# Reordering the calls of five engine programs and the loads in a two-layer cross-attention kernel

## The chip, the cores and the metric

The kernel runs on the 8 cores of one Trainium2 chip. Each core takes 4 of the 32 sequences (256 tokens, two tiles of 128) and does all of its work alone; nothing passes between cores. The metric is the device time in microseconds of the slowest core. Times inside a trace are microseconds from the start of that core's span.

## The reference

Two layers follow each other. The first, for every token x and its context c:

```
memory_proj = c @ W_mem.T
attn  = softmax(x @ memory_proj.T / sqrt(256))          # 64 x 64 in each sequence
mctx  = attn @ memory_proj
gate  = sigmoid(concat[x, mctx] @ W_gate.T + b_gate)
x     = rmsnorm(x + gate * mctx) * norm_w
```

The second has two experts (v and l); a token's mask bits say which one's result it keeps:

```
qkv  = where(vm, n(x) @ v_qkv, n(x) @ l_qkv)             # n = rmsnorm with weight
x   += where(vm, ctx @ v_dense, ctx @ l_dense)           # ctx: causal self attention, 16 heads of 16, rotary
x   += cross_attention(n(x) @ cq_w, c @ ckv_w) @ cdense_w  # 16 heads of 8
x   += where(vm, mlp_v(n(x)), mlp_l(n(x)))               # silu(gate) * up @ down, inner 688
```

All data are fp32.

## The kernel before

One straight program is written for each engine. No scheduler stands between the source and the chip: an engine carries out its calls in the order in which they are written, waits at each for the semaphores that the call names, and everything behind a waiting call waits too. SyncE (SP) issues all loads in the same way, from one queue.

Most steps are functions of a tile `t` (0 or 1); attention steps also have a kind `k` (0 self, 1 cross) and a half of the heads `c`. For self attention TensorE (PE) runs `qkv_high`, `qkv_low`, `qkv_values`, turns keys and queries (`keys_t`, `queries_t`), and computes `scores`; VectorE (DVE) finds the maxima (`highest`), PE subtracts them (`less_top`), ScalarE (ACT) takes the exponential (`probs`), PE turns the result (`probs_t`), ACT copies it out (`probs_t_out`), PE multiplies by the values (`values`), DVE divides (`context`), PE turns it (`context_t`) and projects it (`dense`), DVE adds it to the residual (`add_dense`). Cross attention is the same, with `cross_input_t`, `cross_q`, `cross_scores`, `cross_context_t`, `cross_dense`, `add_cross`. For the MLP, DVE multiplies the residual by the norm weights (`x3_weigh`), ACT and DVE cut that into a high and a low part (`mi_high`, `mi_low`), PE turns both (`mlp_input_t`), ACT and DVE copy them out (`mi_high_out`, `mi_low_out`); then PE does three column parts `gate_up(t, j)`, ACT and DVE the activation (`tanh_part`, `mlp`), PE turns it (`turn_h`) and does `down`.

Weights come in 15 chunks: 0 to 3 qkv, 4 dense, 5 to 10 gate and up (two for each part `j`), 11 to 14 down. Each lands in one of 5 stage buffers (chunk n in buffer n % 5). Before PE uses a chunk it is split: ACT (or DVE) rounds it into a high part, `split_chunk` (or `split_hi`), and DVE or GpSimd (POOL) takes the low part as the difference, `split_lo`. The load of the next chunk into the buffer waits for that `split_lo`:

```python
def load_chunk(n):
    if n >= RING:
        sp.wait_ge(w_lo_r[n % RING], turn(n - RING))
    sp.dma_start(stage[...], src).then_inc(raw_in[n % RING], 16)

def split_lo(n):                       # POOL; DVE has the same
    pool.wait_ge(w_hi_r[n % RING], turn(n))
    pool.tensor_tensor(lo, stage[...], f32(hi), ALU.subtract).then_inc(w_lo_r[n % RING], 1)
```

Products of an all-zero tile `idle` stand between the steps of PE (`first_warm`, `warm_start`, `warm_gate`, `warm_probs`, `warm_norm`); their results are not used.

Of the kernel before, what the change touches and what calls it, by code (L numbers as in the profile page):

```python
# [49 lines left out]
def build_program(nc, a, out):  # L50
    with ExitStack() as ctx:
# [207 lines left out]
        def _(sp):  # L259
# [34 lines left out]
        def _(act):  # L294
# [232 lines left out]
            split_chunk(9)
            split_chunk(6)
            ctx_t_out(1)
            squares_x2(0)  # L530
            x2_t_out(0)
            ck_blocks()
            cq_out(0)
            split_chunk(8)
            squares_x2(1)
            x2_t_out(1)
            probs(0, 1, 0)
            cq_out(1)
            probs(0, 1, 1)
            probs_t_out(0, 1, 0)  # L540
            probs_t_out(0, 1, 1)
            probs(1, 1, 0)
            probs(1, 1, 1)
            cctx_t_out(0)
# [3 lines left out]
            mi_high(0)  # L548
            cctx_t_out(1)
            mi_high_out(0)  # L550
            squares_x3(1)
            mi_high(1)
            split_chunk(14)
            mi_high_out(1)
            split_chunk(13)
            tanh_part(0, 0)
            tanh_part(0, 1)
            split_chunk(12)
            tanh_part(0, 2)
            split_chunk(11)  # L560
            tanh_part(1, 0)
            split_h(0, 0)
            tanh_part(1, 1)
            split_h(0, 1)
            split_h(0, 2)
            split_h(1, 0)
            tanh_part(1, 2)
# [4 lines left out]
        def _(dve):  # L572
# [214 lines left out]

            idle_zeros()
            fixed_columns()
            softmax0_and_picks()  # L790
            bias_low()
            positions()
            split_hi(0)
            split_lo(0)
            fuse(0)
            fuse(1)
            split_lo(1)
            split_hi(3)
            split_lo(2)
            split_lo(3)  # L800
            weigh(0)
            split_ft(0)
            weigh(1)
            split_ft(1)
            rotary(0, 1)
            rotary(0, 0)
            k_out(0)
            ones_in_blocks()
# [128 lines left out]
        def _(pe):  # L937
# [21 lines left out]
            def warm_start():  # L959
                idle_product(H(0))  # L960
# [537 lines left out]
```

## Time and profile before

| what | value |
|---|---|
| time, median of 3 runs | 85.05 us (84.99 to 85.28) |
| time of the profiled execution | 85.09 us |
| its span, slowest core (core 7) | 83.3 us |
| spans of the cores | 81.8 to 83.3 us |
| what lies around the span | 85.09 - 83.3 = 1.8 us |
| TensorE busy | 76.2 us, 92% of the span |
| ACT, DVE, POOL busy | 58%, 52%, 37% |

The time of a run is a little more than the span of its slowest core, so what shortens that core's span shortens the time. An engine's busy share is no limit by itself: PE's 92% includes the tails of its pipelined products, and what counts is which engine the next step waits for.

### The profile page before, as it was taken

How to read it: one execution, taken by the hardware profiler on the slowest of the kernel's cores; microseconds unless marked ns; L12 is line 12 of the kernel's file. 1: busy time of each engine (PE TensorE's matmuls, PEld its weight loads, DVE VectorE, ACT ScalarE, POOL GpSimd, SP SyncE). 2: the span in 40 equal slices, each digit the busy share in tenths (PEclk: the TensorE clock that was granted, in tenths of full speed). 3: DMA queues.
4: the chain of work that ended last, by engine and by line, in shares of the span. 5: the costliest groups of instructions: out<-in, count | busy, mean ns of one | idle time of the engine just before them, and what ended most of it. 6: DMA issues, size and time to landing. Idle time of an engine off the chain costs nothing.

```text
span 83.3 us, 1634 instructions; the slowest of 8 cores (81.8 to 83.3 us)
## 1 busy us (share of the span) xinstructions
PE 76.2 (92%) x615; PEld 62.0 (74%) x615; DVE 43.7 (52%) x118; ACT 48.4 (58%) x117; POOL 31.2 (37%) x36
## 2 busy tenths in 40 slices
PE   4979999999999979999969999888999999999960
PEld 4968864787979658788827687647898878887950
DVE  2000695999898944346772625492493046603720
ACT  6005949796389999988997588444566306103000
POOL 4600000004422999607309901993609920000000
PEclk9999999999999999999999999999999999999999
DMA  0888981490893039700280000006400000000011
GB/s 3 267 185 253 279 320 44 122 366 16 230 401 140 0 74 347 181 4 0 67 309 10 0 0 0 8 0 222 155 0 0 0 0 0 8 0 0 12 51 63
DMA packets 3321, 8.61 MB, mean 103 GB/s; under 512 B 369, under 2 KB 882, under 8 KB 3314
## 3 DMA queue, kind: packets, MB, share of 16 engines
q1 hardware_dynamic: 3314, 8.52, 32.1%
q8 instruction: 5, 0.08, 0.4%
q14 instruction: 2, 0.02, 0.1%
HBM read 8.25 MB, written 0.26 MB: 102 GB/s over the span
## 4 chain that ended last, share of the span: by engine, by line
PE 71%; ACT 11%; DVE 6%; DMA 5%; issue 3%; DVEq 0%
PE ps L939 61%; PE ps L1175 6%; DMA xw<-in_xw 5%; ACT vblk L296 3%; ACT ckblk L296 2%; DVE f L749 2%; PE ps L1270 1%; PE ps L1029 1%; DVE res L595 1%; ACT dense_hi L296 1%; ACT v_tok L296 1%; ACT q_t L296 1%; DVE top L707 1%; ACT sm L428 1%; DVE t_lo L761 1%
## 5 line engine op out<-in xcount | busy, mean ns | idle before, releaser
L859 POOL TENSOR_TENSOR gu_lo<-stage,gu_hi 128x1024 fp32r<-128x1024 f32 (+1 forms) x6 | 12.8, 2138 | 6.4 <-ACT gu_hi L296 6.4
L863 POOL TENSOR_TENSOR rms<-mean_sq,minus_half 128x1 f32<-128x1 f32 x6 | 3.6, 596 | 17.7 <-ACT sm L311 10.8
L939 PE MATMUL ps<-gu_hi,t_hi 128*128 128x512 f32 (+1 forms) x24 | 9.2, 383 | 0.0
L939 PE MATMUL ps<-gu_lo,t_hi 128*128 128x512 f32 (+1 forms) x24 | 8.9, 371 | 0.0
L939 PE MATMUL ps<-idle 128*128 128x256 f32 x31 | 7.0, 362 | 1.2 <-DVE idle L598 1.2
L859 POOL TENSOR_TENSOR down_lo<-stage,down_hi 128x1024 fp32r<-128x1024 f32 (+1 forms) x3 | 6.1, 2034 | 4.0 <-ACT down_hi L296 4.0
L707 DVE TENSOR_REDUCE top<-ps 128x8 fp32r<-128x512 f32 x8 | 5.2, 686 | 3.6 <-PE ps L939 3.6
L471 ACT ACTIVATE h<-ps,norm_half 128x256 f32<-128x256 f32 (+1 forms) x6 | 2.7, 452 | 7.4 <-PE ps L939 7.4
L939 PEld LDWEIGHTS ps<-idle 128*128 128x128 f32 x31 | 5.7, 251 | 1.4 <-DVE idle L598 1.2
L939 PE MATMUL ps<-gu_hi,t_lo 128*128 128x512 f32 (+1 forms) x24 | 6.1, 377 | 0.6 <-DVE t_lo L761 0.6
L592 DVE TENSOR_TENSOR h_lo<-ps,h_hi 128x256 fp32r<-128x256 f32 x6 | 2.4, 424 | 7.8 <-ACT h_hi L296 7.7
L939 PE MATMUL ps<-down_hi,h_hi 128*128 128x256 f32 (+1 forms) x18 | 5.8, 324 | 0.0
L939 PE MATMUL ps<-down_hi,h_lo 128*128 128x256 f32 (+1 forms) x18 | 5.7, 319 | 0.0
L296 ACT ACTIVATE gu_hi<-stage 128x1024 fp32r<-128x1024 f32 (+1 forms) x6 | 5.6, 960 | 0.0
L939 PE MATMUL ps<-qkv_hi,t_hi 128*128 128x512 f32 (+1 forms) x16 | 5.5, 347 | 0.0
L939 PEld LDWEIGHTS ps<-gu_hi,t_lo 128*128 128x128 f32 x24 | 4.3, 188 | 1.7 <-DVE t_lo L761 1.0
L939 PE MATMUL ps<-qkv_lo,t_hi 128*128 128x512 f32 (+1 forms) x16 | 5.4, 338 | 0.0
L1175 PE MATMUL ps<-ident,sm 128*128 128x128 f32 x32 | 5.1, 283 | 0.1
L296 ACT ACTIVATE sm<-ps 128x512 f32<-128x512 f32 x8 | 4.7, 598 | 0.9 <-PE ps L1175 0.8
L939 PEld LDWEIGHTS ps<-gu_hi,t_hi 128*128 128x128 f32 x24 | 4.5, 188 | 0.9 <-ACT t_hi L296 0.3
L939 PEld LDWEIGHTS ps<-gu_lo,t_hi 128*128 128x128 f32 x24 | 4.5, 188 | 0.6
L939 PE MATMUL ps<-down_lo,h_hi 128*128 128x256 f32 (+1 forms) x15 | 4.8, 318 | 0.0
(183 smaller groups left out, 186.1 us busy)
## 6 DMA issues: line engine op xcount, KB each, us to landing
stage<-in_w_gu SPq DMA_DIRECT2D x4, 512.0 KB, 5.2
stage<-in_w_qkv SPq DMA_DIRECT2D x4, 384.0 KB, 8.3
stage<-in_w_down SPq DMA_DIRECT2D x2, 512.0 KB, 4.2
stage<-in_w_gu SPq DMA_DIRECT2D x2, 352.0 KB, 3.6
stage<-in_w_dense SPq DMA_DIRECT2D x1, 512.0 KB, 5.4
w_late<-in_w_late SPq DMA_DIRECT2D x1, 512.0 KB, 6.7
xw<-in_xw SPq DMA_DIRECT2D x1, 384.0 KB, 4.2
gxf<-in_gxf SPq DMA_DIRECT2D x1, 313.0 KB, 5.6
```

Source lines behind the costliest of these rows:

```text
L296: return act.activation(out_, in_, ACT.Copy, scale=scale)
L428: act.activation(sm[:, t, c, :].rearrange("p (j n) -> p j n", j=2), half_banks(t, c), ACT.Exp, scale=float(HD) ** -0.5 if k == 0 else rms[ ...
L471: act.activation(h_part(t, j), ps[:, part_bank(t, j), 0:PARTS[j]], ACT.Tanh, scale=norm_half[:, t:t + 1]).then_inc(th_r, 1)
L592: return dve.tensor_tensor(out_, full, f32(hi_part), ALU.subtract)
L595: return dve.scalar_tensor_tensor(out=out_, in0=in0, scalar=factor, in1=in1, op0=ALU.mult, op1=ALU.add)
L707: dve.tensor_reduce(top[:, t, c, :].rearrange("p (j g) -> p j g", j=2), half_banks(t, c).rearrange("p j (g s) -> p j g s", s=S), AX_X, ALU ...
L749: dve.tensor_tensor(f[:, t, 0:D], res[:, t, 0:D], ln_mlp, ALU.mult).then_inc(mi_r, 1)
L761: dve.tensor_copy(t_lo[:, :, :, tile(t)], ps[:, H(t), :].rearrange("p (k e n) -> p k e n", k=KD, e=E)).then_inc(mit_lo_r, 1)
L859: pool.tensor_tensor(lo, stage[0:rows, n % RING, 0:cols], f32(hi), ALU.subtract).then_inc(w_lo_r[n % RING], 1)
L863: pool.tensor_tensor(rms[:, n, t:t + 1], mean_sq[:, n, t:t + 1], minus_half[:, :], ALU.pow).then_inc(rms_r[n], 1)
L939: return pe.matmul(o, lhs, rhs, start=start, stop=stop, skip_group_check=True)
L1175: last = pe.transpose(ps[:, SC(t, c), i * P:(i + 1) * P], sm[:, t, c, i * P:(i + 1) * P], ident[:, :])
```

## The change

Every call of before is there again, once; none is added or taken away, and no size is changed. Only their order differs, in all five programs and in the loads. The loads: the context `c_t` goes ahead of `xw` (w_mem and x), qkv chunk 2 ahead of 0 and 1, and chunks 7, `w_late` and 4 ahead of 5. Between the first idle products and the landing of `xw`, PE now turns the context (`ctx_tok`), and `gm_product` stands ahead of `scores0`. Tile 0 of self attention runs further ahead of tile 1. POOL does the split of the dense chunk first, and among the gate and up chunks 8 first, then 9, 7, 5, 6.

```diff
             # SP
+            sp.dma_start(c_t[:, :], a["c_t"]).then_inc(c_in, 16)
             sp.dma_start(xw[:, :], a["xw"]).then_inc(xw_in, 16)
-            sp.dma_start(c_t[:, :], a["c_t"]).then_inc(c_in, 16)
...
+            load_chunk(2)
             load_chunk(0)
             load_chunk(1)
-            load_chunk(2)
             load_chunk(3)
             sp.dma_start(norm0[:, :], a["norm0"]).then_inc(norm0_in, 16)
-            load_chunk(5)
-            load_chunk(4)
             load_chunk(7)
             sp.dma_start(w_late[:, :], a["w_late"]).then_inc(late_in, 16)
-            load_chunk(6)
-            load_chunk(10)
+            load_chunk(4)
+            load_chunk(5)
             load_chunk(8)
             load_chunk(9)
+            load_chunk(6)
             load_chunk(14)
             load_chunk(12)
+            load_chunk(10)
...
             # ACT
             exp0()
+            split_chunk(2)
+            p0_t_out()
             gm_out()
...
+            x2_t_out(0)
+            split_chunk(8)
+            cq_out(0)
+            ctx_t_out(1)
             split_chunk(9)
+            squares_x2(0)
             split_chunk(6)
...
             # POOL
-            split_lo(5)
+            split_lo(4)
+            root(0, 0)
             cross_q_weights()
             root(0, 1)
-            split_lo(4)
+            split_lo(8)
+            root(2, 0)
+            split_lo(9)
             split_lo(7)
-            split_lo(9)
-            root(2, 0)
             root(2, 1)
-            split_lo(10)
+            split_lo(5)
             split_lo(6)
             root(3, 0)
             mlp_factors(0)
-            split_lo(8)
+            split_lo(10)
+            split_lo(11)
             root(3, 1)
...
             # PE
             first_warm(12)
+            ctx_tok()
+            warm_start()
+            warm_start()
+            warm_start()
+            wmt()
+            q0_product()
+            gm_product()
+            scores0()
...
+            mlp_input_t(0)
             cross_context_t(1)
-            mlp_input_t(0)
+            gate_up(0, 0)
             cross_dense(1)
-            gate_up(0, 0)
+            gate_up(0, 1)
             mlp_input_t(1)
```

Two places show how rows move. First POOL, from the end of its small set-up work on. `gu_lo` rows are the splits of gate and up chunks (704 columns: chunks 9 and 10), `dense_lo` that of chunk 4, `rms` rows are calls of `root`. Before:

```order
L859 TENSOR_TENSOR gu_lo<-stage,gu_hi 128x1024
L906 TENSOR_TENSOR w_late<-w_late,gxf 128x128 x2
L863 TENSOR_TENSOR rms<-mean_sq,minus_half 128x1
L859 TENSOR_TENSOR dense_lo<-stage,dense_hi 128x1024
L859 TENSOR_TENSOR gu_lo<-stage,gu_hi 128x1024
L859 TENSOR_TENSOR gu_lo<-stage,gu_hi 128x704
L863 TENSOR_TENSOR rms<-mean_sq,minus_half 128x1 x2
L859 TENSOR_TENSOR gu_lo<-stage,gu_hi 128x704
L859 TENSOR_TENSOR gu_lo<-stage,gu_hi 128x1024
L863 TENSOR_TENSOR rms<-mean_sq,minus_half 128x1
```

The same stretch of POOL's program now:

```order
L859 TENSOR_TENSOR dense_lo<-stage,dense_hi 128x1024
L863 TENSOR_TENSOR rms<-mean_sq,minus_half 128x1
L906 TENSOR_TENSOR w_late<-w_late,gxf 128x128 x2
L863 TENSOR_TENSOR rms<-mean_sq,minus_half 128x1
L859 TENSOR_TENSOR gu_lo<-stage,gu_hi 128x1024
L863 TENSOR_TENSOR rms<-mean_sq,minus_half 128x1
L859 TENSOR_TENSOR gu_lo<-stage,gu_hi 128x704
L859 TENSOR_TENSOR gu_lo<-stage,gu_hi 128x1024
L863 TENSOR_TENSOR rms<-mean_sq,minus_half 128x1
L859 TENSOR_TENSOR gu_lo<-stage,gu_hi 128x1024 x2
L863 TENSOR_TENSOR rms<-mean_sq,minus_half 128x1
```

Before, the first two gate and up rows are chunks 5 and 7; now the first is chunk 8, then come 9, 7, 5, 6, the last two in one row, and `root(3, 0)` behind them.

Second DVE, from the cross attention's last divisions to the first activation of the MLP. `res<-ps,res` is `add_cross`, `f<-res,w_late` is `x3_weigh`, `mi_lo` is `mi_low`, `inv` with `cctx_n` is `context(t, 1)`, `t_lo` is `mi_low_out`. Before:

```order
L753 TENSOR_TENSOR res<-ps,res 128x256
L749 TENSOR_TENSOR f<-res,w_late 128x256
L715 RECIPROCAL inv<-ps 128x16
L719 TENSOR_TENSOR cctx_n<-ps,inv 128x8x8 x2
L592 TENSOR_TENSOR mi_lo<-f,mi_hi 128x256
L753 TENSOR_TENSOR res<-ps,res 128x256
L749 TENSOR_TENSOR f<-res,w_late 128x256
L761 CAST t_lo<-ps 128x4x128
```

Now:

```order
L753 TENSOR_TENSOR res<-ps,res 128x256
L749 TENSOR_TENSOR f<-res,w_late 128x256
L592 TENSOR_TENSOR mi_lo<-f,mi_hi 128x256
L715 RECIPROCAL inv<-ps 128x16
L719 TENSOR_TENSOR cctx_n<-ps,inv 128x8x8 x2
L761 CAST t_lo<-ps 128x4x128
L753 TENSOR_TENSOR res<-ps,res 128x256
L749 TENSOR_TENSOR f<-res,w_late 128x256
```

`mi_low(0)` has moved ahead of `context(1, 1)`, and `mi_low_out(0)` ahead of `add_cross(1)` and `x3_weigh(1)`.

## Rows read from the trace of the kernel before

**Rows 1.** The page, part 1: busy time (share of the span) and instructions of each engine.

```profile
PE 76.2 (92%) x615; PEld 62.0 (74%) x615; DVE 43.7 (52%) x118; ACT 48.4 (58%) x117; POOL 31.2 (37%) x36
```

**Rows 2.** Timeline of PE at the start: start, duration, [idle before <- releaser].

```profile
5.02 1.11 PE L1029 MATMUL ps<-ident,xw 128*128 128x128 f32 x4 [0.49 <-DMA xw<-in_xw]
...
7.91 0.38 PE L1022 MATMUL ps<-ident,c_t 128*128 128x128 f32 x2
...
11.06 0.30 PE L1055 MATMUL ps<-ident,p 128*128 128x128 f32 x1
```

**Rows 3.** Loads: issue on SP's queue; size and us from issue to landing.

```profile
1.16 0.42 SPq L267 DMA_DIRECT2D c_t<-in_c_t  x1
...
c_t<-in_c_t SPq DMA_DIRECT2D x1, 128.0 KB, 4.2
...
2.95 0.43 SPq L264 DMA_DIRECT2D stage<-in_w_qkv  x1
...
stage<-in_w_qkv SPq DMA_DIRECT2D x1, 384.0 KB, 7.3
```

**Rows 4.** Timeline of PE in self attention.

```profile
28.09 0.44 PE L1129 MATMUL ps<-ident,sm 128*128 128x128 f32 x2 [0.18 <-ACT v_tok L296]
...
29.81 0.50 PE L939 MATMUL ps<-causal_r,ident_r 128*128 128x256 f32 x2 [0.60 <-ACT q_t L296]
...
36.16 0.66 PE L939 MATMUL ps<-vblk,sm 128*64 128x34 f32 x16
36.79 0.47 PE L939 MATMUL ps<-dense_hi,ctx_hi 128*128 128x512 f32 x1
...
38.49 0.38 PE L1201 MATMUL ps<-ident,ctx_n 128*128 128x128 f32 x2
...
39.59 0.42 PE L1219 MATMUL ps<-ident,res 128*128 128x128 f32 x2
```

**Rows 5.** Timeline of ACT: copies, one split of a gate and up chunk, `mi_high(0)`.

```profile
11.39 0.28 ACT L296 ACTIVATE p<-ps 128x128 f32<-128x128 f32 x1 [0.48 <-PE ps L1055]
...
40.04 0.39 ACT L296 ACTIVATE x_t<-ps 128x256 f32<-128x256 f32 x1
...
42.05 1.05 ACT L296 ACTIVATE gu_hi<-stage 128x1024 fp32r<-128x1024 f32 x1
...
51.63 0.42 ACT L296 ACTIVATE mi_hi<-f 128x256 fp32r<-128x256 f32 x1
```

**Rows 6.** Timeline of POOL: three of its rows in cross attention and MLP.

```profile
38.09 1.70 POOL L859 TENSOR_TENSOR gu_lo<-stage,gu_hi 128x704 fp32r<-128x704 f32 x1 [3.31 <-ACT gu_hi L296]
...
43.58 0.55 POOL L863 TENSOR_TENSOR rms<-mean_sq,minus_half 128x1 f32<-128x1 f32 x1 [2.88 <-ACT kblk L311]
...
53.13 2.39 POOL L859 TENSOR_TENSOR gu_lo<-stage,gu_hi 128x1024 fp32r<-128x1024 f32 x1
```

**Rows 7.** Timeline of DVE between cross attention and MLP.

```profile
51.17 0.43 DVE L749 TENSOR_TENSOR f<-res,w_late 128x256 f32<-128x256 f32 x1
51.76 0.26 DVE L715 RECIPROCAL inv<-ps 128x16 f32<-128x16 f32 x1 [0.17 <-PE ps L939]
52.05 0.36 DVE L719 TENSOR_TENSOR cctx_n<-ps,inv 128x64 f32<-128x64 f32 x2
52.32 0.41 DVE L592 TENSOR_TENSOR mi_lo<-f,mi_hi 128x256 fp32r<-128x256 f32 x1
...
54.35 1.44 DVE L749 TENSOR_TENSOR f<-res,w_late 128x256 f32<-128x256 f32 x1
```

**Rows 8.** Timeline of PE from `cross_dense(1)` to the end of `gate_up(0, 0)`.

```profile
53.16 0.70 PE L939 MATMUL ps<-w_late,cctx_t 128*128 128x256 f32 x2
53.72 0.50 PE L939 MATMUL ps<-gu_hi,t_hi 128*128 128x512 f32 x1
...
56.45 1.20 PE L939 MATMUL ps<-gu_hi,t_lo 128*128 128x512 f32 x4 [0.61 <-DVE t_lo L761]
57.49 0.40 PE L939 MATMUL ps<-diag,mi_hi 128*128 128x256 f32 x2
```

More of the change, by code:

```diff
@@ L548, in _ @@
             mi_high(0)
+            mi_high_out(0)
+            split_chunk(10)
+            split_chunk(12)
             cctx_t_out(1)
-            mi_high_out(0)
+            tanh_part(0, 0)
+            mi_high(1)
+            tanh_part(0, 1)
             squares_x3(1)
-            mi_high(1)
+            mi_high_out(1)
+            split_h(0, 0)
+            tanh_part(0, 2)
+            split_chunk(13)
             split_chunk(14)
[L554 to L559, printed above, removed]
             split_chunk(11)
+            split_h(0, 1)
             tanh_part(1, 0)
-            split_h(0, 0)
-            tanh_part(1, 1)
-            split_h(0, 1)
             split_h(0, 2)
             split_h(1, 0)
+            tanh_part(1, 1)
             tanh_part(1, 2)
@@ L1309, in _ @@
             x_tok(0)
-            x_tok(1)
-            wmt()
-            q0_product()
             warm_start()
             warm_start()
-            warm_start()
-            warm_start()
-            warm_start()
-            ctx_tok()
-            scores0()
-            gm_product()
+            x_tok(1)
             gate_x(0, 0)
+            gate_x(1, 0)
             gate_x(0, 1)
-            gate_x(1, 0)
             probs0_t()
             gate_x(1, 1)
+            gate_bias(1)
             attend0()
-            gate_bias(1)
             gate_bias(0)
@@ L1344, in _ @@
             qkv_values(0)
+            qkv_high(1, 0)
             qkv_high(1, 1)
             keys_t(0)
+            queries_t(0)
             qkv_low(1)
-            queries_t(0)
             mask(0)
+            scores(0)
             qkv_values(1)
-            scores(0)
+            less_top(0, 0, 0)
+            less_top(0, 0, 1)
             keys_t(1)
+            probs_t(0, 0, 0)
             queries_t(1)
             mask(1)
-            less_top(0, 0, 0)
+            probs_t(0, 0, 1)
             scores(1)
-            less_top(0, 0, 1)
-            probs_t(0, 0, 0)
+            values(0, 0, 0)
+            values(0, 0, 1)
             less_top(1, 0, 0)
-            probs_t(0, 0, 1)
+            ctx_kv()
+            context_t(0)
             less_top(1, 0, 1)
-            values(0, 0, 0)
             probs_t(1, 0, 0)
-            values(0, 0, 1)
+            dense(0)
             probs_t(1, 0, 1)
-            values(1, 0, 0)
-            context_t(0)
-            values(1, 0, 1)
-            dense(0)
             warm_probs(1, 0)
             warm_probs(1, 0)
+            values(1, 0, 0)
+            cross_input_t(0)
+            values(1, 0, 1)
+            cross_q(0)
             context_t(1)
-            ctx_kv()
-            cross_input_t(0)
+            cross_scores(0)
             dense(1)
-            cross_q(0)
-            cross_scores(0)
+            less_top(0, 1, 0)
+            less_top(0, 1, 1)
             cross_input_t(1)
-            less_top(0, 1, 0)
+            probs_t(0, 1, 0)
+            probs_t(0, 1, 1)
             cross_q(1)
-            less_top(0, 1, 1)
-            probs_t(0, 1, 0)
+            values(0, 1, 0)
             cross_scores(1)
-            probs_t(0, 1, 1)
-            values(0, 1, 0)
+            warm_probs(0, 1)
+            values(0, 1, 1)
             less_top(1, 1, 0)
-            values(0, 1, 1)
             less_top(1, 1, 1)
+            cross_context_t(0)
             warm_norm()
             probs_t(1, 1, 0)
+            cross_dense(0)
+            probs_t(1, 1, 1)
             warm_norm()
-            cross_context_t(0)
-            probs_t(1, 1, 1)
-            cross_dense(0)
             values(1, 1, 0)
```

103 lines of the change are left out of this document (45 added, 58 removed).

## The prediction

> **What bounds the kernel now.** I read the page's busy shares first, then the timeline of each engine on the slowest core, looking at what ends each gap. PE is busy for 76.2 of 83.3 us [rows 1]: a new order can only take out gaps of PE, or move work into them. Between its first product and the end of the MLP the larger ones are 0.49 at the first load [rows 2], 0.18 and 0.60 in self attention, on copies of ACT [rows 4], and 0.61 in `gate_up(0, 0)`, on DVE's copy of the low part [rows 8]; three more in cross attention bring the sum to about 3.0. From 57.49 [rows 8] to the end PE runs without a gap, so the MLP's tail moves as a block with the moment at which `gate_up(0, 0)` is done. The prediction is about that moment.
>
> One row explains the gap of 0.61. `x3_weigh`, res times weights, takes 0.43 for tile 0 and 1.44 for tile 1 [rows 7]. Same form, same operands; in the second case POOL is in a 1024-column `split_lo` from 53.13 to 55.52 [rows 6], and the DVE row ends at 55.79, 0.27 behind it. So a DVE operation that reads two SBUF tensors is held until POOL's large split ends. `mi_low`, of the same kind, takes its normal 0.41 beside POOL's small work [rows 7].
>
> **The start.** `c_t` now lands first and `xw` second. `c_t`, issued second at 1.16, took 4.2 [rows 3], to 5.36; `xw` landed shortly before PE's 5.02 [rows 2]. In the second place `xw` lands between 4.98 (bytes decide) and 5.4 (the place in the queue decides). In return `ctx_tok`, about 0.3 from 7.91 on [rows 2], moves ahead of that landing, together with one idle product of 0.12, and the four turns of x, 0.9 from 5.02 while PE was still slow [rows 2], move to a time when PE is faster and each such pair takes about 0.3. `probs0_t` before stands at 11.06 [rows 2]; it moves by 0 to -0.5. Its copy by ACT (11.39, [rows 5]) now has `split_chunk(2)` ahead, whose load takes the place of the one issued at 2.95 and landed after 7.3 [rows 3], 10.25; with 0.84 for the split ACT is free at 11.1. So no more than 0.3 is gained there; behind it `gate_bias(1)` stands ahead of `attend0` and fills what is left. I take -0.25 for everything that follows, bounds 0 and -0.5. `gm_product` ahead of `scores0` costs nothing on this core: its load, third in the queue as before, lands at 5.8, before PE comes to it.
>
> **Self attention.** Count what PE has to do before `cross_input_t(0)`, which stands at 39.59 [rows 4]. All of it is still ahead of that call, except `values(1, 0, 1)` (36.16 to 36.79, 0.63) and `context_t(1)` (0.22 from 38.49), which now come behind. The gaps of 0.18 and 0.60 [rows 4] go too, because ACT's splits of chunks 5, 4 and 7 no longer stand directly ahead of the second copies, and PE has tile 0's `less_top` and `probs_t` to do meanwhile; one or two new waits of 0.15 for `values_out(1)` and `probs` I count within the bounds. Sum: 0.25 + 0.63 + 0.22 + 0.78 = 1.9, so `cross_input_t(0)` stands at 37.7, and ACT's `x2_t_out(0)` at 38.2 instead of 40.04 [rows 5]. Bounds of this lead: 1.1 (the gaps come back elsewhere) and 2.3.
>
> Tile 1 pays. `add_dense(1)` now stands behind `highest(0, 1, ...)` and `cross_q(1)` behind both `probs_t` of tile 0; by the same count `cross_scores(1)` keeps its time to within 0.2, and with it the softmax chain of tile 1 behind it, up to `values(1, 1, 1)`. The lead lies in what PE does meanwhile, and in tile 0's MLP input.
>
> **POOL, which is late next.** In the new order POOL stands at `split_lo(8)`, which needs ACT's `split_chunk(8)`, and that is written directly behind `x2_t_out(0)`. Chunks 7 and 5 are rounded long before (ACT does them at about 23 and 26) but their low parts are behind chunk 8 in POOL's program: POOL idles for some 8 us. ACT does chunk 8 at 38.5 to 39.45 (before at 42.05, [rows 5]). Then POOL has, without a gap, five splits and two roots: 2.37 (8) + 0.55 + 1.68 (9) + 2.37 (7) + 0.55 + 2.37 (5) + 2.37 (6) = 12.3 by the rows of 2.39, 1.70 and 0.55 [rows 6]. `split_lo(5)` ends at 49.3 and `split_lo(6)` at 51.7. PE needs them in `gate_up(0, 0)`, later than 53: no wait there.
>
> But `x3_weigh(0)` falls into it. Before it ran at 51.17; `cross_dense(0)` now stands ahead of the last `probs_t` (0.5 earlier) and the start gives 0.25, so DVE asks for it at about 50.4, in the middle of `split_lo(6)`. By the row of 1.44 it ends 0.27 behind the split: 51.95, 1.15 later than it could. The Trainium skill, SBUF — State Buffer, section "SBUF: two separate sides", says of the port pair that DVE and GpSimd share that it is a lock held for a whole instruction, the loser waiting and not slowed; this trace agrees, with 1.44 against 0.43. By the letter of that rule the held operation would run in full behind the split, 0.15 later than by the row, and the end would come 0.15 later.
>
> From 51.95: `mi_high(0)` 0.42 [rows 5], `mi_low(0)` 0.41, then `context(1, 1)`, 0.26 + 0.36 [rows 7], as DVE's order has it, then `cross_context_t(1)` on PE, 0.15, and some 0.1 of hops: `gate_up(0, 0)` starts at 53.65, as good as before (53.72, [rows 8]). Two things still differ. `cross_dense(1)`, which stood ahead of it from 53.16 [rows 8], comes behind it, about 0.35. And the gap of 0.61 goes, since `mi_low_out(0)` no longer stands behind `x3_weigh(1)`; with what the last product's tail hides, the gap is 0.76. So `gate_up(0, 0)` and `cross_dense(1)` are done at 57.49 - 0.07 - 0.76 + 0.35 = 57.0. This is **0.5** earlier than 57.49 [rows 8].
>
> **The MLP.** The rest of PE's work is the same and runs on. The late splits have cover: chunk 10's load now waits for `split_lo(5)` (49.3) and lands at about 53, when ACT gets to it; POOL's `split_lo(11)` waits for ACT behind `tanh_part(0, 2)`, near 64.5, and holds `root(3, 1)`, so `tanh_part(1, 0)` comes at 68 instead of 65.71, but `turn_h(1, 0)`, the first to need it, stands at 70.5. `split_lo(12)` ends near 71.5, needed by `down(0)` at 72.3. If that cover of 0.8 were gone, each tenth more would be paid in full. `x3_weigh(1)` at 57.5 finds POOL idle.
>
> **Sum.** The profiled execution took 85.09 for a span of 83.3; minus 0.5 gives 84.6. The median, 85.05, is 0.04 lower: **84.55 us**. Its own range is 84.2 to 84.9: 0.15 by the lock, 0.25 either way for the start and the new waits; a lead outside of that is the business of the rivals.
>
> **The rivals.**
> *Tile 0's input escapes the split.* If DVE asks for `x3_weigh(0)` before 49.3, it runs at the boundary between `split_lo(5)` and `split_lo(6)`, and the 1.15 are not lost. Then `gate_up(0, 0)` starts as soon as `context(1, 1)` allows, near 53.1, and all of the lead counts: 85.05 - 1.2 = 83.85. For it: the margin is only 1.1 us at the end of two long chains. Against it: both chains begin at the same `cross_input_t(0)`.
> *POOL's chain starts late (slower).* Everything hangs on `split_chunk(8)`, which in ACT's program stands behind `ck_blocks`, `residual(1)` and `x2_t_out(0)`. Each tenth that it is later moves `split_lo(6)`, `x3_weigh(0)` and `gate_up(0, 0)` by a tenth. From 0.5 later (a lead of 1.4 instead of 1.9) nothing is left; at a lead of 0.8, the start's gain gone and the gaps back, the time is 85.05 - 0.5 + 1.1 = 85.65. For it: POOL's idle 8 us leave it no reserve. Against it: the lead is a count of PE's rows.
> *The order does nothing.* The gaps taken from one tile come back in the other, as the unmoved `cross_scores(1)` suggests, and the tail starts where it did: 85.05. For it: PE is at 92%. Against it: the gap in `gate_up(0, 0)` has a cause that the new order removes.
>
> **How the numbers follow.** I give the forecast 0.48, the escape 0.24, the late chain 0.16, no change 0.12. A measurement of this kernel can tell 0.3%, 0.26 us, from no change (its runs span 0.29). Faster by more is 0.24 and about four fifths of the forecast, 0.62; within it the rest of the forecast and no change, 0.22; slower 0.16. The range 83.7 to 85.4 holds the forecast, no change, most of the escape and half of the late chain.
>
> **What would show it.** Right: `x3_weigh(0)` at 1 us or more while `x3_weigh(1)` is back at 0.43; POOL idle until `split_chunk(8)` near 39.4, then busy to 51.7; `x2_t_out(0)` near 38.2; no gap inside `gate_up(0, 0)`; `probs0_t` at or a little ahead of 11. Wrong: `x3_weigh(0)` at 0.43 (the escape), `x2_t_out(0)` later than 38.7 (the late chain), or a gap of PE behind 57, above all at `turn_h(1, 0)` or in `down(0)`. On cores where `gate_x`'s and `gm_product`'s loads land late PE may idle near 6; this would count only if such a core became the slowest.

## The result: slower, by a term that was not in the sum

The changed kernel took **86.78 us** against 85.06 for the kernel before in the same session: a ratio of 1.0187, 95% interval 1.0153 to 1.0221. The forecast was 84.55 with a range of 83.7 to 85.4, so it missed on the far side. The profiled execution took 86.72 us, 1.63 more than that of before. Here and below a ratio leaves out the executions in which a whole die was slower at a lower clock, or which lie over 1.5% above the fastest of the same kernel (four of the six of e10, which therefore has none), and the count of cores in the table of runs leaves out one execution of e11 of the first kind.

First the spans of its cores (core, span, mean granted clock of TensorE):

```profile
core 0: 82.4 us, clock 1.000
...
core 2: 82.4 us, clock 1.000
core 3: 83.6 us, clock 1.000
...
core 7: 84.9 us, clock 1.000
```

Core 2 is 0.9 below the slowest span of before (83.3) and core 7 is 1.6 above it. The metric is the slowest of eight, so the question is what happened to core 7 alone. The page's first row still says that PE is the busy engine; compared with [rows 1] its busy time rose by 1.8 us though the work is the same:

```profile
PE 78.0 (92%) x615; PEld 63.6 (75%) x615; DVE 44.0 (52%) x118; ACT 47.5 (56%) x117; POOL 30.5 (36%) x36
```

The start of PE on core 7 (start, duration, engine, line, what, count of rows, and in brackets the idle time before with what ended it), the counterpart of [rows 2]:

```profile
1.36 2.93 PE L939 MATMUL ps<-idle 128*128 128x256 f32 x12 [1.36 <-DVE idle L598]
4.09 0.63 PE L1022 MATMUL ps<-ident,c_t 128*128 128x128 f32 x2
4.37 0.99 PE L939 MATMUL ps<-idle 128*128 128x256 f32 x3
6.42 0.69 PE L1015 MATMUL ps<-ident,xw 128*128 128x128 f32 x2 [1.06 <-DMA xw<-in_xw]
6.90 1.91 PE L939 MATMUL ps<-xw 128*128 128x256 f32 x4
8.61 1.91 PE L939 MATMUL ps<-w_l,xw 128*128 128x256 f32 x4
10.45 0.45 PE L939 MATMUL ps<-c_t,q 128*64 128x64 f32 x8
...
13.15 0.27 PE L1055 MATMUL ps<-ident,p 128*128 128x128 f32 x1
```

and the same on core 0 of the same execution:

```profile
4.37 0.70 PE L939 MATMUL ps<-idle 128*128 128x256 f32 x3
5.79 0.44 PE L1015 MATMUL ps<-ident,xw 128*128 128x128 f32 x2 [0.72 <-DMA xw<-in_xw]
6.07 1.03 PE L939 MATMUL ps<-xw 128*128 128x256 f32 x4
6.93 1.03 PE L939 MATMUL ps<-w_l,xw 128*128 128x256 f32 x4
7.89 0.45 PE L939 MATMUL ps<-c_t,q 128*64 128x64 f32 x8
...
10.59 0.27 PE L1055 MATMUL ps<-ident,p 128*128 128x128 f32 x1
```

Two things are to be seen. PE waits for `xw` on both cores, 1.06 and 0.72. And on core 7 the two products behind the wait, `q0_product` (6.90) and `gm_product` (8.61), take 1.91 for four rows instead of 1.03, and the two rows ahead of them (`wmt`, 6.42) take 0.69 instead of 0.44. From the start of `q0_product` to `scores0` that is 3.55 instead of 1.82. `probs0_t` comes at 13.15 instead of 11.06, **2.09** later. From there to VectorE's last row it took 82.31 - 13.15 = 69.16, before 80.68 - 11.06 = 69.62: the rest of the kernel is 0.46 shorter. The two add up to the whole difference of the profiled executions: 2.09 - 0.46 = 1.63. Of the 2.09, 3.55 - 1.82 = 1.73 is PE's pace.

That rest looks as forecast. ACT (`x2_t_out(0)`, then the split of chunk 8; compare [rows 5]):

```profile
40.37 0.39 ACT L296 ACTIVATE x_t<-ps 128x256 f32<-128x256 f32 x1
40.65 1.05 ACT L296 ACTIVATE gu_hi<-stage 128x1024 fp32r<-128x1024 f32 x1
```

POOL, which stands idle for 8.78 until that split is done, and then goes from split to split (compare [rows 6]):

```profile
41.78 2.39 POOL L859 TENSOR_TENSOR gu_lo<-stage,gu_hi 128x1024 fp32r<-128x1024 f32 x1 [8.78 <-ACT gu_hi L296]
...
49.11 4.67 POOL L859 TENSOR_TENSOR gu_lo<-stage,gu_hi 128x1024 fp32r<-128x1024 f32 x2
```

DVE's `x3_weigh` of tile 0 and of tile 1 (compare [rows 7], where the long one is tile 1's):

```profile
52.39 1.67 DVE L749 TENSOR_TENSOR f<-res,w_late 128x256 f32<-128x256 f32 x1
...
59.76 0.43 DVE L749 TENSOR_TENSOR f<-res,w_late 128x256 f32<-128x256 f32 x1
```

and PE from `mlp_input_t(0)` to `cross_dense(1)` (compare [rows 8]):

```profile
54.57 0.50 PE L939 MATMUL ps<-diag,mi_hi 128*128 128x256 f32 x2 [0.49 <-ACT mi_hi L296]
55.03 0.51 PE L939 MATMUL ps<-diag,mi_lo 128*128 128x256 f32 x2
55.58 0.33 PE L1231 MATMUL ps<-ident,cctx_n 128*128 128x128 f32 x1
55.76 0.50 PE L939 MATMUL ps<-gu_hi,t_hi 128*128 128x512 f32 x1
...
58.67 0.59 PE L939 MATMUL ps<-w_late,cctx_t 128*128 128x256 f32 x2
58.91 0.58 PE L939 MATMUL ps<-gu_hi,t_hi 128*128 128x512 f32 x1
```

`x3_weigh(0)` now takes 1.67 and ends at 54.06, 0.28 behind the end of POOL's pair of splits (49.11 + 4.67 = 53.78). PE waits 0.49 at `mlp_input_t(0)` for the copy that follows it, and there is no gap inside `gate_up(0, 0)`.

In the next two executions of the changed kernel the slowest spans are 84.7 (cores 5 and 7) and 85.0 (core 4), again at a mean granted clock of 1.00. But three other cores there, with spans of 83.5 to 84.5, have a mean of 0.98, which no core of the profiled execution has (0.999 or more). So a second loss was to be looked for.

### The profile page after: what moved, and what is told of

It is laid out like the page before. It is cut to its first block, busy times and chain, and to the rows that moved or that the text cites. A ratio compares the mean times of both kernels' runs of the same rounds, so it can differ in the third digit from the quotient of the medians.

```text
span 84.9 us, 1634 instructions; the slowest of 8 cores (82.4 to 84.9 us)
## 1 busy us (share of the span) xinstructions
PE 78.0 (92%) x615; PEld 63.6 (75%) x615; DVE 44.0 (52%) x118; ACT 47.5 (56%) x117; POOL 30.5 (36%) x36
## 2 busy tenths in 40 slices
DMA packets 3321, 8.61 MB, mean 101 GB/s; under 512 B 369, under 2 KB 882, under 8 KB 3314
## 4 chain that ended last, share of the span: by engine, by line
PE 78%; DVE 9%; DMA 6%; ACT 2%; issue 1%; SPq 0%; DVEq 0%
PE ps L939 68%; DMA xw<-in_xw 6%; PE ps L1175 4%; DVE top L707 2%; DVE f L749 2%; PE ps L1270 1%; DVE res L595 1%; PE ps L1219 1%; DVE cctx_n L719 1%; PE ps L1015 1%; PE ps L1231 1%; PE ps L1201 1%; DVE inv L715 1%; DVE ctx_n L719 1%; ACT sm L428 1%
## 5 line engine op out<-in xcount | busy, mean ns | idle before, releaser
L939 PE MATMUL ps<-idle 128*128 128x256 f32 x31 | 8.7, 399 | 1.4 <-DVE idle L598 1.4
L296 ACT ACTIVATE h_hi<-ps 128x256 fp32r<-128x256 f32 x6 | 2.3, 384 | 9.3 <-PE ps L1270 7.6
L878 POOL TENSOR_SCALAR both<-mean_sq 128x1 f32<-128x1 f32 x2 | 0.5, 266 | 14.7 <-ACT sm L311 14.7
L767 DVE SCALAR_TENSOR_TENSOR h<-h,ps 128x256 f32<-128x256 f32 (+1 forms) x6 | 2.3, 388 | 5.0 <-ACT h L471 5.0
```

The costliest lines, as they stand in the source:

```text
L296: return act.activation(out_, in_, ACT.Copy, scale=scale)
L767: dve.scalar_tensor_tensor(out=x, in0=x, scalar=1.0, in1=bank[:, 0:width], op0=ALU.add, op1=ALU.mult).then_inc(tg_r, 1)
L939: return pe.matmul(o, lhs, rhs, start=start, stop=stop, skip_group_check=True)
```

## The experiments

Theory 1: the load order is the loss, since `xw` lands later and PE stands idle. Theory 2: the order of PE's start is. The clock theory, formed after the first four runs: PE's pace on single cores is, at the start and once more in the MLP, whatever the orders. All times are medians; ratios are to the kernel before on the same chip, with a 95% interval. "Cores at 0.98" counts cores with a mean granted clock under 0.985 over all executions. For e10 the lowest and highest time stand in place of a ratio.

| run | what differs | us | ratio | cores at 0.98 |
|---|---|---|---|---|
| changed kernel | | 86.78 | 1.0187 [1.0153, 1.0221] | 5 of 32 |
| e1 | changed, `xw` first | 86.42 | 1.0143 [1.0122, 1.0164] | 15 of 48 |
| e2 | before, `c_t` first | 87.58 | 1.0244 [1.0213, 1.0275] | 2 of 48 |
| e3 | changed, nine idle products at the start | 86.48 | 1.0161 [1.0141, 1.0182] | 24 of 40 |
| e4 | changed, old start | 87.17 | 1.0211 [1.0185, 1.0238] | 32 of 56 |
| e5 | e3 + four idle products ahead of the MLP | 85.27 | 1.0019 [1.0002, 1.0036] | 0 of 96 |
| e6 | e4 + the same four | 85.65 | 1.0078 [1.0044, 1.0111] | 0 of 80 |
| e7 | e4 + POOL's splits 7, 5 first | 84.75 | 0.9964 [0.9944, 0.9985] | 0 of 88 |
| e8 | before + POOL's split 8 earlier | 84.44 | 0.9908 [0.9876, 0.9940] | 0 of 48 |
| e9 | before, two idle products less | 85.23 | 0.9998 [0.9982, 1.0014] | 0 of 96 |
| e10 | changed + the four of e5 alone | 86.70 | (85.22 to 87.02) | 1 of 48 |
| e11 | e3 + POOL's splits 7, 5 first | 84.59 | 0.9924 [0.9898, 0.9951] | 0 of 48 |
| e12 | head of before, then changed, POOL as e7 | 86.35 | 1.0144 [1.0102, 1.0187] | 2 of 48 |
| e13 | before, four idle products less | 85.22 | 0.9986 [0.9968, 1.0004] | 0 of 96 |
| e14 | e9 + `cross_dense(1)` late | 87.67 | 1.0289 [1.0257, 1.0321] | 15 of 48 |
| e15 | e7 + `split_lo(2)` later | 85.64 | 1.0036 [1.0015, 1.0057] | 1 of 96 |
| e16 | changed, `xw` first with its own order, POOL as e7 | **84.19** | 0.9872 [0.9848, 0.9896] | 0 of 48 |

### Which part of the change: e1 to e4

e1, the changed kernel:
```diff
-sp.dma_start(c_t[:, :], a["c_t"]).then_inc(c_in, 16)
 sp.dma_start(xw[:, :], a["xw"]).then_inc(xw_in, 16)
+sp.dma_start(c_t[:, :], a["c_t"]).then_inc(c_in, 16)
```


> The changed kernel with one edit: xw is loaded first again and c_t second; all programs of the engines stay as changed. Theory 1 (the loss is the load order: xw lands later, TensorE stands idle for it and on some cores stays at the lower clock level through q0 and gm_product): xw lands at 4.0 to 4.9 us, the wait for xw at wmt is gone or is replaced by a shorter one for c_t at ctx_tok (c_t landed 4.2 us after its issue at 1.17 in the kernel before), the slowest core's probs0_t comes at 10.3 to 11.3 instead of 13.15, and the time is 84.3 to 85.3. Theory 2 (the loss is the order on TensorE: gm_product ahead of scores0, x_tok behind, fewer idle products): 86.3 to 87.0 as in the changed kernel.

e2, the kernel before:
```diff
+sp.dma_start(c_t[:, :], a["c_t"]).then_inc(c_in, 16)
 sp.dma_start(xw[:, :], a["xw"]).then_inc(xw_in, 16)
-sp.dma_start(c_t[:, :], a["c_t"]).then_inc(c_in, 16)
```


> The kernel before with one edit: c_t is loaded first and xw second. Theory 1: xw lands 1 to 2 us later, x_tok waits 1 to 2 us for it, and the time rises by 0.8 to 2.5 us, to 85.9 to 87.6. Theory 2: within 0.3 us of the kernel before, since the idle products and the order on TensorE are those of before.

e3, the changed kernel:
```diff
 ctx_tok()
-warm_start()   # x3
+warm_start()   # x9
 wmt()
```


> The changed kernel with one edit: nine idle products instead of three between ctx_tok and wmt, so that TensorE does not stand idle while xw is on its way (3 took 0.70 us at the upper level and 0.99 at the lower one; nine take about 1.1 to 2.2). xw still lands second. If the gap in TensorE's work is what keeps the late core at the lower level through q0 and gm_product (1.91 us each instead of 1.03), the late cores come back to the others: the slowest core's probs0_t at 11 to 12 and a time of 85.0 to 85.9. If the lower level there has nothing to do with the gap: 86.3 to 87.2. If the order on TensorE is the loss: 86.5 or more.

e4, the changed kernel:
```diff
-c_t's load, xw's load
+xw's load, c_t's load
-ctx_tok, 3 warm_start, wmt, q0_product, gm_product, scores0, 2 warm_start, x_tok(0), ...   # PE
+x_tok(0), x_tok(1), wmt, q0_product, 5 warm_start, ctx_tok, scores0, gm_product, ...       # PE
-mask_tables, c_tok_out(0), wmt_out, q0_out, bias_high, c_tok_out(1), exp0, split_chunk(2)  # ACT
+wmt_out, q0_out, mask_tables, c_tok_out(0), bias_high, exp0, gm_out, c_tok_out(1)          # ACT
+split_chunk(2) behind am_out(1)                                                            # ACT
```


> The changed kernel with the whole start of the kernel before: the order of the first two loads, of TensorE up to gate_bias(0), of ScalarE up to am_out(0) and of VectorE up to positions; all behind that as changed, the later loads too. The part of the change behind the start alone is then left. From the two traces it took 69.16 us from probs0_t to VectorE's last row against 69.62: 0.46 less. Theory 1 and 2: 84.4 to 84.8, faster than before by 0.3 to 0.6. Theory 3 (part of the loss sits behind the start, and the two single executions hide it): 85.1 or more.

e2 met Theory 1: moving the one load costs the kernel before 2.4%. There PE waits 0.38 to 2.39 us for `xw`, and on five of eight cores `q0_product` then takes 1.91 or 1.92. But e1 and e4 missed it. With `xw` first the changed kernel gained only 0.36, which lies in the range of Theory 2, and with the whole old start it lost 0.39, where both theories had a gain (84.4 to 84.8). Two reasons show in the traces. In e1 the order of PE still has `ctx_tok` first, so PE waits for `c_t` instead, 0.26 to 0.98, and on cores 4 and 6 `q0_product` is at 1.91 again. And e1, e3 and e4 share a loss that starts far from the start. e3 is the plain case: its nine idle products do what was hoped (`probs0_t` at 11.73 at the latest; `q0_product` at 1.03 on all cores but one), and the time stays. The table of windows (window, its length, then busy time and rows of PE, weight loads, DVE, ACT, POOL, then granted clock, DMA share, GB/s) of core 0 in e3:

```profile
50.00:52.00 2.00, 1.74 (x35) 1.29 (x34) 1.70 (x2) 1.23 (x4) 2.00 (x2) 1.00 0.74 204
52.00:54.00 2.00, 1.77 (x6) 1.42 (x7) 1.48 (x5) 1.41 (x4) 0.97 (x3) 0.70 0.74 180
54.00:56.00 2.00, 2.00 (x6) 1.60 (x5) 0.16 (x1) 1.16 (x3) 1.69 (x1) 0.50 0.56 199
```

and of core 1 in the same execution:

```profile
50.00:52.00 2.00, 1.50 (x32) 1.18 (x31) 1.52 (x2) 1.16 (x4) 1.91 (x3) 1.00 0.85 298
52.00:54.00 2.00, 1.95 (x9) 1.40 (x10) 1.48 (x5) 1.60 (x3) 0.93 (x3) 1.00 0.96 225
54.00:56.00 2.00, 2.00 (x11) 1.59 (x10) 0.00 (x0) 0.79 (x2) 1.48 (x1) 1.00 0.11 39
```

Both cores run the same program with the same wait of 0.50 at `mlp_input_t(0)`. On core 0 the granted clock falls to 0.50, the lower of the two levels (1.2 instead of 2.4 GHz), some 0.55 us behind the end of the wait (52.23), inside `mlp_input_t(0)`, and PE carries out six rows in 54 to 56 instead of eleven. From `probs0_t` to the end core 0 takes 70.45, core 1 69.27: a loss of 1.2. In e4 three cores lose about 1.4 to 1.5 in this way (71.55 on core 0, 70.02 on core 1). In e3 five of eight cores did.

### Idle products in two places: e5, e6, e10

e5 (the start as in e3) and e10 (the start as changed), the changed kernel; e6 is e4 with the same four:
```diff
 warm_norm()
+warm_norm()   # x4
 mlp_input_t(0)
```


> The changed kernel, all its orders kept, with idle products added in two places: nine instead of three between ctx_tok and wmt (as in the run before), and four more ahead of mlp_input_t(0), where TensorE waited 0.49 us for mi_hi. Clock theory (the whole loss is TensorE's lower level on single cores: at the start in q0 and gm_product, and for some 3.5 us from gate_up(0,0) on, each behind a gap in TensorE's work): no core shows a granted clock under 0.99 from 52 to 58 us, the cores' spans are 82.2 to 83.6, and the time is 84.5 to 85.4. Order theory (the new order itself costs the time, the clock only goes with it): 86.2 to 86.8 as with the nine products alone.

> The changed kernel with the old start, plus four more idle products ahead of mlp_input_t(0). With the old start alone it took 87.17 us, and three of eight cores had a granted clock of 0.50 for about 3.5 us from 53.5 us on. Clock theory: the fall is gone, the spans are 82.4 to 83.4 as those of the undisturbed cores there, and the time is 84.6 to 85.2. If the 0.5 us gap there is not what lets the clock fall: 86.5 to 87.4.

> The changed kernel with only the four idle products ahead of mlp_input_t(0) added; its start is as changed. The fourth corner beside 86.78 (neither), 86.48 (nine at the start) and 85.27 us (both). Clock theory: no core shows the fall at gate_up(0,0), but one or two in eight still run q0 and gm_product at the lower level (1.91 us each), with a mean clock of 1.00 and a span of 84.4 to 85: the time is 86.0 to 86.8. If the fall at gate_up(0,0) is the whole loss: 85.0 to 85.5.

This is the decisive square. Neither: 86.78. Start alone: 86.48. MLP alone: 86.70. Both: 85.27. Ten products whose results nobody uses take 1.5 us off the changed kernel, with every order kept, and neither half does much by itself, because with either loss left one of eight cores nearly always has it. In five of the six executions of e10 one to four cores are at 84.7 to 85.2, nearly all with a mean clock of 1.00: in its profiled execution cores 0 and 5, with `q0_product` at 1.91 and `probs0_t` at 12.88. In e3 they are at 0.98. e5 has neither, in 96 spans, and at 85.27 it lies well below the 86.2 to 86.8 that was expected if the new order itself were the loss. Late cores at a clock of about 1.00 are not the changed start's alone: with the start of before, 3 of the 10 executions of e6 and 2 of the 12 of e13 have one (86.5 to 87.0 us); no trace of one of these was kept. e6 ended 0.45 above its expected range: no core fell, but the old start put ahead of the changed splits has a flaw of its own (below).

### The held operation: e7, e8, e11

e7 (e4) and e11 (e3), POOL:
```diff
-split_lo(8), root(2, 0), split_lo(9), split_lo(7), root(2, 1), split_lo(5), split_lo(6)
+split_lo(7), split_lo(5), split_lo(8), root(2, 0), split_lo(9), root(2, 1), split_lo(6)
```


> The changed kernel with the old start, and with POOL's split_lo(7) and split_lo(5) ahead of split_lo(8), in the 8.8 us in which POOL stood idle; the last two splits then lie behind x3_weigh(0) no longer. x3_weigh(0) takes about 0.43 us instead of 1.67, mi_hi comes 1.2 us sooner and the 0.49 us wait at mlp_input_t(0) is gone without an idle product added. If that wait is what lets the clock fall: no fall, and 84.0 to 84.8 us. If the clock falls for what lies ahead of it (short products of the cross attention, the 0.71 us wait at cross_input_t(1)): 86.0 to 87.0. If VectorE's work of the self attention is held by the two moved splits instead: later by 0.3 to 1 at context_t(0).

> The changed kernel with nine idle products at the start and with POOL's split_lo(7) and split_lo(5) ahead of split_lo(8), no idle products added at mlp_input_t(0). x3_weigh(0) at 0.43 us, no wait at mlp_input_t(0), no fall of the clock: 84.6 to 85.1, less than with the four added products (85.27) by what these take (0.5 us at most). If the fall comes back: 86.4.

e8, the kernel before, POOL:
```diff
+split_lo(8)
 root(3, 0)
 mlp_factors(0)
-split_lo(8)
```


> The kernel before with one edit: POOL's split_lo(8) ahead of root(3, 0), so that it runs in the idle time ahead of 51.75 us and not from 53.13 to 55.5 beside x3_weigh(1). Theory of the held VectorE operation: x3_weigh(1) takes 0.43 us instead of 1.44, the gap of 0.61 us inside gate_up(0,0) goes, and the time falls by 0.4 to 0.7 us to 84.4 to 84.7. Rival: that gap is taken over by another wait there (root(3, 0) now comes later and the tanh behind it), or the operation is slow for a reason of its own: 84.9 to 85.3.

POOL in e7, with the two splits in what was idle time and the last one done at 49.0:

```profile
31.50 4.69 POOL L859 TENSOR_TENSOR gu_lo<-stage,gu_hi 128x1024 fp32r<-128x1024 f32 x2
40.32 2.39 POOL L859 TENSOR_TENSOR gu_lo<-stage,gu_hi 128x1024 fp32r<-128x1024 f32 x1 [4.13 <-ACT gu_hi L296]
...
46.65 2.35 POOL L859 TENSOR_TENSOR gu_lo<-stage,gu_hi 128x1024 fp32r<-128x1024 f32 x1
```

DVE's `x3_weigh(0)` behind it in e7, and both `x3_weigh` in e8:

```profile
50.93 0.42 DVE L749 TENSOR_TENSOR f<-res,w_late 128x256 f32<-128x256 f32 x1
```

```profile
50.88 0.43 DVE L749 TENSOR_TENSOR f<-res,w_late 128x256 f32<-128x256 f32 x1
...
54.07 0.43 DVE L749 TENSOR_TENSOR f<-res,w_late 128x256 f32<-128x256 f32 x1
```

1.67 becomes 0.42 and 1.44 becomes 0.43 when POOL's split lies elsewhere. In e8 the gap of 0.61 in `gate_up(0, 0)` is gone and the kernel before gains 0.62 us by one moved line: the size of the gap. In e7 and e11 the wait at `mlp_input_t(0)` is gone, the clock did not fall on any core, and nothing had to be filled; e7's moved splits did not hold the self attention (the wait for `ctx_n` at `context_t(1)` is 0.24 as in the changed kernel).

### What lets the clock fall: e9, e13, e14

e9 and e13, the kernel before, PE (e13 has all four lines):
```diff
 less_top(1, 1, 1)
-warm_norm()            # e13
 probs_t(1, 1, 0)
-warm_norm()            # e13
 cross_context_t(0)
 ...
 values(1, 1, 1)
-warm_norm()            # e9, e13
-warm_probs(0, 1)       # e9, e13
 cross_context_t(1)
```


> The kernel before without the two idle products behind values(1, 1, 1): the wait for cctx_n ahead of cross_context_t(1) then shows as about 0.8 us instead of 0.32, and nothing else is changed. Clock theory: on some cores the granted clock falls to 0.50 from about 53 to 57 us, those cores lose about 1.6 us (a mean clock of 0.98), and the time is 86.2 to 87.0. If gaps of this size don't matter and only the new order of the cross attention lets the clock fall: 84.9 to 85.3.

> The kernel before without any of the four idle products between less_top(1, 1, 1) and cross_context_t(1) (the run before took two of them out: 85.23 us). If the clock falls for too little work in the whole stretch ahead of gate_up(0,0): a granted clock of 0.50 on some cores from 53 us on, and 86.2 to 87. If it takes what the changed order puts there: 84.9 to 85.4.

e14, e9 with:
```diff
 mlp_input_t(0)
-cross_dense(1)
 gate_up(0, 0)
+cross_dense(1)
 ...                     # DVE
+mi_low_out(0)
 add_cross(1), x3_weigh(1)
-mi_low_out(0)
```


> The kernel before without the two idle products behind values(1, 1, 1), and with cross_dense(1) behind gate_up(0, 0) and VectorE's mi_low_out(0) ahead of add_cross(1), as in the changed kernel. If the fall needs gate_up(0,0) right behind the wait and the two products of cross_dense(1) ahead of it kept the clock up: 0.50 on some cores at gate_up(0,0), and 86.0 to 86.8. If not: x3_weigh(1) now comes behind POOL's split and is not held, the gap of 0.6 us inside gate_up(0,0) is gone, and the time is 84.4 to 85.0.

e9 is a miss for the clock theory as I had it, "a gap of this size makes it fall". PE in e9, with a wait longer than the changed kernel's and the products behind it at their full pace (0.40):

```profile
52.69 0.33 PE L1231 MATMUL ps<-ident,cctx_n 128*128 128x128 f32 x1 [0.75 <-DVE cctx_n L719]
...
54.28 0.40 PE L939 MATMUL ps<-gu_lo,t_hi 128*128 128x512 f32 x1
```

In e14 a second wait follows the first within 1.3 us, and on core 0 the products then take 0.63:

```profile
51.72 0.33 PE L1231 MATMUL ps<-ident,cctx_n 128*128 128x128 f32 x1 [0.75 <-DVE cctx_n L719]
...
52.98 0.79 PE L939 MATMUL ps<-gu_hi,t_hi 128*128 128x512 f32 x1 [0.42 <-ACT t_hi L296]
53.57 0.63 PE L939 MATMUL ps<-gu_lo,t_hi 128*128 128x512 f32 x1
...
59.40 0.51 PE L939 MATMUL ps<-diag,mi_hi 128*128 128x256 f32 x2 [1.43 <-ACT mi_hi L296]
```

So in the kernel before one wait of 0.75 is borne, and 0.75 and 0.42 together are not: 15 of 48 cores fell, and on core 0 the granted clock is 0.50 from 53 to 56 us. The idle products that the kernel before has there are worth nothing by themselves (85.23 and 85.22 without two or four). With `cross_dense(1)` in its old place (e9) there is no second wait; whether moving it makes the clock fall with the idle products in place was not run. e14's time also holds a wait of 1.43 for `mi_hi`, which the cores that kept the clock pay as well (spans near 84.3). Why 0.50 is enough in the changed order and 0.75 is not in the old one is **not settled**: what lies ahead of the wait must count too, and no run here tells which part of it.

### Toward a better kernel: e12, e15, e16

e12, e7 with before's first loads in their order, and before's ACT up to `values_out(0)`, DVE up to `highest(0, 0, 0)` and PE up to `keys_t(0)`.


> The kernel before up to the products of query, key and value on every engine (first loads in its order too), behind that the changed order with POOL's split_lo(7) and split_lo(5) ahead of split_lo(8). This leaves out the 0.80 us wait for f that the old start showed when it was put ahead of the changed order of the first splits. From probs0_t to the end the run with that wait took 69.3 us; without it 68.5, against 69.62 of the kernel before: 83.9 to 84.5, at or below the 84.44 of the kernel before with split_lo(8) moved. If the self attention of the changed order needs its own head: 84.6 to 85.2.

e15, e7, DVE:
```diff
-split_lo(2)
 split_hi(0), split_lo(0), fuse(0), fuse(1), split_hi(3)
+split_lo(2)
 split_lo(1)
```


> The changed kernel with the old start and POOL's split_lo(7) and split_lo(5) ahead of split_lo(8) (84.75 us), and with VectorE's split_lo(2) behind split_hi(3) instead of ahead of split_hi(0), since there it held the fused sum: TensorE waited 0.80 us for f ahead of fused_t(0). That wait goes or shrinks to 0.2, the clock does not fall, and the time is 84.0 to 84.4. If the wait for f has another cause: 84.6 to 84.9.

e16, e11 with:
```diff
-c_t's load, xw's load
+xw's load, c_t's load
-ctx_tok, 9 warm_start, wmt, q0_product, gm_product, scores0, 2 warm_start, x_tok(0), 2 warm_start, x_tok(1)    # PE
+3 warm_start, wmt, q0_product, ctx_tok, x_tok(0), x_tok(1), 2 warm_start, scores0, gm_product, 2 warm_start     # PE
-mask_tables, c_tok_out(0), wmt_out, q0_out    # ACT
+mask_tables, wmt_out, q0_out, c_tok_out(0)    # ACT
```


> The changed kernel with xw loaded first, TensorE's start in the order wmt, q0_product, ctx_tok, x_tok, scores0, gm_product (no work of the two loads is waited for ahead of the other), ScalarE's c_tok_out(0) behind q0_out, three idle products as changed, and POOL's split_lo(7) and split_lo(5) ahead of split_lo(8). xw lands at 4 to 5 us, TensorE has no gap, probs0_t comes at 9.6 to 10.9 instead of 10.7 to 11.6 (xw second, nine idle products: 84.59 us), and the time is 83.6 to 84.2. If gxf, and not xw, sets when probs0_t can come: 84.2 to 84.6.

e12 and e15 missed both of their ranges. Both have new waits of PE for copies of ACT: in e12 1.32 for `q_t` and 0.79 for `v_tok`, in e15 1.22 for `v_tok`. The traces show where these come from. Both do `split_lo(2)` later, and the load of chunk 7 goes into the buffer that this split frees: SP issues it at 18.49 and 17.62, in e7 at 14.38, and the load of the dense chunk stands behind it in the queue. ACT then waits for these loads, and the copies stand behind its splits. In e15, the load on SP's queue and ACT's split of the dense chunk:

```profile
17.62 0.33 SPq L264 DMA_DIRECT2D stage<-in_w_gu  x1
...
27.46 1.06 ACT L296 ACTIVATE dense_hi<-stage 128x1024 fp32r<-128x1024 f32 x1 [1.34 <-DMA stage<-in_w_dense]
```

The 0.80 that e4, e6 and e7 show ahead of `fused_t(0)` has another cause: `split_lo(2)` there waits for a split of ACT that was put behind `am_out(1)`; in e15 it is gone.

e16 beats both kernels: 84.19 us, 1.3% under the kernel before. PE on its core 1, where `xw` is there before the idle products end:

```profile
1.36 3.57 PE L939 MATMUL ps<-idle 128*128 128x256 f32 x15 [1.36 <-DVE idle L598]
4.91 0.44 PE L1015 MATMUL ps<-ident,xw 128*128 128x128 f32 x2
5.19 1.03 PE L939 MATMUL ps<-xw 128*128 128x256 f32 x4
...
9.39 1.56 PE L939 MATMUL ps<-gxf,xw 128*128 128x256 f32 x6 [0.60 <-DMA gxf<-in_gxf]
10.79 0.27 PE L1055 MATMUL ps<-ident,p 128*128 128x128 f32 x1
```

It ended at the top of its expected range, and by the rival that was named there: on four of eight cores PE waits 0.27 to 0.72 for `gxf`, and `probs0_t` stands at 9.72 to 11.20. On cores 5, 6 and 7 `q0_product` takes 1.65 to 1.91 though PE has no wait ahead of it; `gm_product` is at 1.13 there.

## Why the prediction was wrong, by its steps

**The start: wrong, in a value and in a missing term.** The step was that `xw` in the second place lands between 4.98 and 5.4, and from it -0.25 for `probs0_t`. `xw`, issued at 1.17, took 3.9 to 5.8 us on the eight cores and landed at 5.1 to 7.0; first in the queue it had taken 3.2 to 4.2 and landed at 3.9 to 4.9. Both bounds were read on one core of one execution ([rows 2], [rows 3]). By waits for loads alone `probs0_t` came at 10.58 to 11.82 on seven cores, where 11.06 was the latest of before. What cost 1.73 more on core 7, and had no term in the sum, is that PE's pace on a core that stands idle there can stay at the lower one through both products behind the wait. It need not: on cores 3 and 4 the three idle products ahead of the wait took 0.99, as on core 7, PE then waited 1.67 and 0.80, and `q0_product` took 1.03. With nine idle products there (e3, e5) it took 1.38 at most on any core. A row at nearly the lower pace was in the trace of before, on core 0, there with no wait ahead of it and with `gm_product` back at 1.13:

```profile
5.61 1.88 PE L939 MATMUL ps<-xw 128*128 128x256 f32 x4
```

The forecast read core 7 alone, where it took 1.13.

**Self attention, POOL: right in the path, 0.2 to 0.4 better than counted.** Taking the late start of 2.09 off, `x2_t_out(0)` stands at 38.28 (forecast 38.2), POOL's chain ends at 51.7 (forecast 51.7), and `gate_up(0, 0)` starts at 53.67 (forecast 53.65). `gate_up(0, 0)` and `cross_dense(1)` are done at 58.91 - 2.09 = 56.8 (forecast 57.0). But the forecast's figures hold the start's 0.25, which did not come; without it they read 38.45, 51.95, 53.9 and 57.25, so this part gained 0.2 to 0.4 more than was counted, and the agreement is partly luck. The tail, which was to move as a block, took 82.31 - 58.91 = 23.40 from there to VectorE's last row, before 80.68 - 57.49 = 23.19, and gave 0.2 of it back.

**The held `x3_weigh(0)`: right.** 1.67 against 0.42 without POOL's split beside it: 1.25 where 1.15 was forecast; it ends 0.28 behind the split, as the row of 1.44 had it (0.27). The rule cited for it, the Trainium skill's SBUF — State Buffer, "SBUF: two separate sides", that DVE and GpSimd hold their shared pair of ports in turn for a whole instruction, agrees with e7, e8 and e11. By its letter the operation would end 0.42 behind the split; it ended 0.28 behind it, and the measured number counts. The rival "escape" did not come true here; e7's order brings it about.

**The MLP: wrong in "The rest of PE's work is the same and runs on", though not on the core that set this result.** The sum held every row of the MLP at the duration of before. On core 7 that is what happened: there is no gap and no slower row behind `gate_up(0, 0)`. No core of that execution has the clock fall there, though all eight wait 0.49 to 0.53 at `mlp_input_t(0)`. The fall came on 5 of 32 cores of the changed kernel, and on 24 of 40 once the start was filled (e3); why it is more frequent then stays open. Where it comes, the rows from `mlp_input_t(0)` on take 1.2 to 1.5 us more, which alone holds the time at 86.48. The change opens the wait for `mi_hi` and moves `cross_dense(1)` behind `gate_up(0, 0)`; the forecast priced that move in time only. The Trainium skill, TensorE: Matmul & The Clock Gate, section "HAM oscillation — how this bites in real kernels", describes waits between stretches of products that bring the clock down again, in a kernel whose waits are several times as long. Here shorter ones are enough: e3 (0.50) and e14 (0.75 and 0.42) show the fall, with 0.50 granted on some cores and 1.00 on others of one execution, and e5, where the wait is filled, does not.

**The sum.** Without both losses the changed order gives 85.27 (e5), 1.0019 of before, not 84.55. On its slowest core (7) `probs0_t` stands at 11.67, 0.61 later than the 11.06 of before, where 0.25 earlier was forecast. From there to VectorE's last row it takes 80.85 - 11.67 = 69.18, which is 0.44 less than 69.62, where 0.25 less was forecast. The added idle products take the place of the waits that they fill. The rivals moved all eight cores alike, while the metric takes the worst. Only the forecast's last sentence lets a single core be late, by the loads of `gate_x` and `gm_product`, and it has no price: `gm_product` did wait 0.40 on core 2, which stayed among the fastest.

## What to carry to other kernels

Before an order that opens or moves a wait of TensorE is costed at the durations of the old trace, look at what those durations are on every core, at the start and behind each wait: a wait of half a microsecond cost 0.5 on one core and 1.7 to 2 on its neighbour. Where many cores run one program, the price of such a wait is that of the unlucky core. And an engine that idles ahead of a long run of weight splits (POOL here) is worth an edit of its own: one moved line gave 0.9% to the kernel before.

## What was not expected of the hardware

- A load of 128 KB ahead in the queue moved the landing of a 384 KB load from 3.2 to 4.2 us after its issue (eight cores of before) to 3.9 to 5.8 (changed). Over all profiled executions it is 2.9 to 4.6 in the first place and 3.0 to 5.8 in the second, so it is the late landings that spread.
- The granted clock reads 1.00 on core 7 of the changed kernel through the start, where four rows of 256 columns take 1.91 instead of 1.03. That TensorE is at its lower level there is read from the durations alone; behind `mlp_input_t(0)` the record shows it, 0.50 on core 0 of e3.
- How long the lower pace lasts at the start differs between cores of one program: `q0_product` took 1.03 on six cores of the kernel before, 1.13 and 1.88 on the others. The Trainium skill, TensorE: Matmul & The Clock Gate, section "Part 1: The HAM clock gate (the "warmup" mystery)", says that the number of products at the lower clock at a kernel's start varies from run to run; the traces agree, and show it between the cores of one execution too.
